# Two attention and expert layers on one core: context tiles normalised ahead, first expert weights loaded a stage sooner

## What was changed

- In `layer0_ffn` and `layer1_ffn` a `FirstExpert` holds the raw weights of the first dense expert. They are loaded in `moe_routes`, on the queue of SyncE; for layer 1 they are also split there.
- During routing of layer 0 the context tiles of batches 0 and 1 are loaded too, and `Ahead.normalise` normalises them on VectorE, in place, before its first product of the expert stage. The reciprocal root comes from an integer guess and three Newton steps.
- `layer1_keys_in` does the normalising of the four tiles of `res` only, and its jobs are reordered.
- The raw weights of the first routed expert are loaded during the first dense expert, those of the second dense expert during the routed blocks.

```diff
-def moe_routes(nc, io, res, ident, XH, Wt, tag, E, route, rows=None):
+def moe_routes(nc, io, res, ident, XH, Wt, tag, E, route, first, rows=None, beside=None):
                 sp.dma_start(gate[:, :, :], io[f"{tag}_gate"]).then_inc(gate_in, 16)
+                first.load(sp)
+                if beside:
+                    beside.load_inputs(sp)
                 r["sync"](sp)
...
+                first.low(pool)
...
+                first.high(act)
                 r["scalar"](act)
```

```diff
+class FirstExpert:
+    def high(self, act):
+        if self.split:
+            act.wait_ge(self.raw_gu_in, 16)
+            for m, (out, raw) in enumerate(self.pieces()):
+                if m == 1:
+                    act.wait_ge(self.raw_d_in, 16 * (2 if self.F % P else 1))
+                act.copy(out[:, HI, :], raw).then_inc(self.w_hi, 1)
+
+    def low(self, pool):
+        if self.split:
+            for m, (out, raw) in enumerate(self.pieces()):
+                pool.wait_ge(self.w_hi, m + 1)
+                pool.tensor_tensor(out[:, LO, :], raw, out[:, HI, :].bitcast(F32), ALU.subtract
+                                   ).then_inc(self.w_lo, 1)
```

```diff
 # moe_experts
-                load(0, True)
+                if loads:
+                    first.load(sp)
...
-                split(0, 0)
+                if loads or not first.split:
+                    split(0, 0)
...
+                beside.normalise(dve)
                 mult(0, 0, 0)
```

```diff
 # Ahead
+    def normalise(self, dve):
+        n, c = 2 * TPB, Counted(self.cstep)
+        tile = lambda i: self.cin[:, i // TPB, i % TPB, :]
+        step = lambda ins: dve.wait_ge(c.sem, c.done(ins))
+        for k in range(2):
+            dve.wait_ge(self.cin_s[k], 16 * TPB)
+        for i in range(n):
+            m = c.done(dve.bn_stats(self.st[:, i, :], tile(i)))
+        dve.wait_ge(c.sem, m)
+        for i in range(n):
+            m = c.done(dve.bn_aggr(self.mv[:, i, :], self.st[:, i, :]))
+        dve.wait_ge(c.sem, m)
+        step(dve.tensor_scalar(self.v[:, :], self.mv[:, :, 1], 1.0, EPS, ALU.mult, ALU.add))
+        step(dve.tensor_scalar(self.z[0][:, :].bitcast(mybir.dt.int32), self.v[:, :].bitcast(mybir.dt.int32), -0.5,
+                               GUESS, ALU.mult, ALU.add))
+        for r, (add, by) in enumerate(((-3.0, -0.5), (-3.0, -0.5), (-3.0, -0.5))):
+            z, z_next = self.z[r % 2], self.z[1 - r % 2]
+            step(dve.tensor_tensor(self.t[:, :], z[:, :], z[:, :], ALU.mult))
+            step(dve.tensor_tensor(self.t[:, :], self.t[:, :], self.v[:, :], ALU.mult))
+            step(dve.tensor_scalar(self.t[:, :], self.t[:, :], add, by, ALU.add, ALU.mult))
+            step(dve.tensor_tensor(z_next[:, :], z[:, :], self.t[:, :], ALU.mult))
+        for i in range(n):
+            c.done(dve.tensor_scalar(tile(i), tile(i), self.mv[:, i, 0:1], self.z[1][:, i:i + 1], ALU.subtract,
+                                     ALU.mult))
```

```diff
 # Dispatch.sync, beside the first dense expert of layer 1
+        self.load_routed(sp)
 # layer1_blocks
-                load(0)
                 load(1)
                 pool.wait_ge(w_lo, 3)
...
                     pool.wait_ge(w_lo, 3 * e + 3)
+                load_after(pool)
...
-                copy_x(0, 0)
                 act.wait_ge(w_in[0], 48)
-                for hi, lo, raw in pieces(0):
+                for n, (hi, lo, raw) in enumerate(pieces(0)):
                     act.copy(hi, raw).then_inc(w_hi, 1)
+                    if n == 0:
+                        copy_x(0, 0)
```

```diff
-JOBS = ((0, 0), (0, 1), (1, 0))
+JOBS = ((1, 0), (0, 0), (0, 1))
 # layer1_keys_in
-                sp.wait_ge(y_lo, NJ)
+                sp.wait_ge(y_lo, 1)
                 sp.dma_start(kv_d[1][:, :, :, 0:S], later[:, :, :, :].bitcast(F32)).then_inc(kv_out, 16)
...
-                for j in range(NJ):
-                    pe.wait_ge(xhat, TPB * (j + 1))
+                for j, (b, m) in enumerate(JOBS):
+                    if m:
+                        pe.wait_ge(xhat, TPB)
                     for t in range(TPB):
+                        tile = xh[:, t, :] if m else cin[:, b, t, :]
```

More of the change, by code:

```diff
@@ L540, in _, with weight_pieces, load_weights @@
                     for_batches(act, emit)
-def moe_routes(nc, io, res, ident, XH, Wt, tag, E, route, rows=None):
+def weight_pieces(F, Wgu, Wd, raw_gu, raw_d):
+    whole = F // P
+    yield Wgu[:, :, :], raw_gu[:, :]
+    if whole:
+        yield (Wd[:, :, 0:whole, :].rearrange("p a f d -> p a (f d)"),
+               raw_d[:, 0:whole, :].rearrange("p f d -> p (f d)"))
+    if F % P:
+        yield Wd[0:F % P, :, whole, :], raw_d[0:F % P, whole, :]
+def load_weights(sp, io, source, e, F, raw_gu, raw_d, raw_gu_in, raw_d_in):
+    whole = F // P
+    sp.dma_start(raw_gu[:, :], io[f"{source}_gu"][bass.ds(e, 1)].rearrange("a p n -> (a p) n")).then_inc(raw_gu_in, 16)
+    if whole:
+        sp.dma_start(raw_d[:, 0:whole, :], io[f"{source}_d"][bass.ds(e, 1), 0:whole * P].rearrange(
+            "a (f p) d -> p (a f) d", p=P)).then_inc(raw_d_in, 16)
+    if F % P:
+        sp.dma_start(raw_d[0:F % P, whole:whole + 1, :], io[f"{source}_d"][bass.ds(e, 1), whole * P:F].rearrange(
+            "a p d -> p a d")).then_inc(raw_d_in, 16)
@@ new lines, with __init__, pieces, load @@
+class FirstExpert:
+    def __init__(self, sb, sem, io, tag, source, e, F, split, raw=None):
+        self.io, self.source, self.e, self.F, self.split = io, source, e, F, split
+        NF = -(-F // P)
+        self.raw_gu, self.raw_d = raw or (sb(f"{tag}_raw_gu", [P, 2 * DC * F]), sb(f"{tag}_raw_d", [P, NF, D]))
+        if split:
+            self.Wgu = sb(f"{tag}_Wgu0", [P, 2, 2 * DC * F], F32R)
+            self.Wd = sb(f"{tag}_Wd0", [P, 2, NF, D], F32R)
+        self.raw_gu_in, self.raw_d_in, self.w_hi, self.w_lo = (
+            sem(f"{tag}_{n}") for n in ("raw_gu_in", "raw_d_in", "w_hi", "w_lo"))
+    def pieces(self):
+        return weight_pieces(self.F, self.Wgu, self.Wd, self.raw_gu, self.raw_d)
+    def load(self, sp):
+        load_weights(sp, self.io, self.source, self.e, self.F, self.raw_gu, self.raw_d, self.raw_gu_in, self.raw_d_in)
+    def high(self, act):
[11 more added lines that the diff above has]
+                                   ).then_inc(self.w_lo, 1)
@@ L754, in before_add, with load_inputs @@
         pass
+    def load_inputs(self, sp):
+        pass
+    def normalise(self, dve):
+        pass
     def at_end(self, pool):
@@ L766, in moe_experts @@
 def moe_experts(nc, io, res, ident, XH, Wt, tag, NX, F, source=None, skip=0, column=0, beside=Nothing(),
-                tokens_in=None):
+                tokens_in=None, first=None):
     source = source or tag
@@ L779, in moe_experts @@
         sb, ps, sem = scope(nc, ctx)
[L780 to L783, removed]
+        loads = first is None
+        first = first or FirstExpert(sb, sem, io, tag, source, skip, F, True)
+        raw_gu, raw_d = first.raw_gu, first.raw_d
+        raw_gu_in, raw_d_in, w_hi, w_lo = first.raw_gu_in, first.raw_d_in, first.w_hi, first.w_lo
+        Wgu, Wd = ([first.Wgu], [first.Wd]) if first.split else ([], [])
+        for k in range(len(Wgu), min(2, NX)):
+            Wgu.append(sb(f"{tag}_Wgu{k}", [P, 2, GU], F32R))
+            Wd.append(sb(f"{tag}_Wd{k}", [P, 2, NF, D], F32R))
         sl = sb(f"{tag}_sl", [P, 2, S])
@@ L790, in moe_experts @@
         pY = [ps(f"{tag}_pY{k}", [P, TPB, D]) for k in range(2)]
-        (raw_gu_in, raw_d_in, w_hi, w_lo, gu_done, silu_done, mult_done, hi_done, lo_done, d_done, added) = (
-            sem(f"{tag}_{n}") for n in ("raw_gu_in", "raw_d_in", "w_hi", "w_lo", "gu_done", "silu_done",
+        (gu_done, silu_done, mult_done, hi_done, lo_done, d_done, added) = (
+            sem(f"{tag}_{n}") for n in ("gu_done", "silu_done",
                                         "mult_done", "hi_done", "lo_done", "d_done", "added"))
@@ L797, in pieces @@
             k = e2 % 2
[L798 to L803, removed]
+            return weight_pieces(F, Wgu[k], Wd[k], raw_gu, raw_d)
         tail = NX % 2 or 2
@@ L821, in _ @@
             def _(sp):
[L822 to L833, removed]
-                load(0, True)
+                if loads:
+                    first.load(sp)
                 if NX > 1:
                     with sp.Fori(1, NX) as e:
-                        load(e)
+                        sp.wait_ge(w_lo, NW * e)
+                        load_weights(sp, io, source, e + skip, F, raw_gu, raw_d, raw_gu_in, raw_d_in)
                 beside.sync(sp, added, 2 * TPB)
@@ L984, in _ @@
                 for_units(dve, emit)
+GUESS = float(0x5F3759DF)
 class Ahead(Nothing):
@@ L1000, in __init__ @@
         self.out = [sem(f"w_out{k}") for k in range(2)]
+        n = 2 * TPB
+        self.st, self.mv, self.v = sb("c_cst", [P, n, 6]), sb("c_cmv", [P, n, 2]), sb("c_cv", [P, n])
+        self.t, self.z = sb("c_ct", [P, n]), [sb(f"c_cz{k}", [P, n]) for k in range(2)]
+        self.cstep = sem("c_cstep")
```

(114 more changed lines are left out.)

## What the kernel has to compute

```python
x = x + _L0_xattn_ref(_layernorm(x), ctx_1024, Wq, bq, Wk, bk, Wv, bv, Wo, bo, 16)   # 16 heads of 16
x = x + _L0_ffn_ref(_layernorm(x), ...)       # 16 experts of width 128, 4 per token, and a shared one
x = x + _L1_xattn_ref(ctx_1024, mask, _layernorm(x), gm, bm, gl, bl, Wq, Wk, Wv, Wo)  # 16 heads of 64
x = x + _L1_ffn_ref(_layernorm(x), ...)       # 8 experts of width 352, 2 per token, shared width 704

# second attention: keys and values come from context and tokens together
x = _layernorm(features, gm, bm)              # features: ctx_1024
lat = _layernorm(latents, gl, bl)
kv_input = jnp.concatenate([x, lat], axis=1)
k, v = kv_input @ Wk, kv_input @ Wv

# experts, both layers
g = silu(x @ w_gate[e]) * (x @ w_up[e])
y = sum over chosen e of weight[e] * (g @ w_down[e])
```

## Where the time went without the edit

| | |
|---|---|
| time, median of 3 runs | 3395.5 us (3389.04 to 3395.71) |
| profiled execution: its own time, span | 3391.4 us, 3389.7 us |
| mean granted TensorE clock | 0.956 |
| TensorE matmuls busy | 3139.7 us, 93% |
| VectorE, ScalarE, GpSimd busy | 65%, 40%, 49% |
| layer 0 experts: weight load issued, ScalarE's first cast, first matmul | 335.64, 338.40, 340.46 us |
| VectorE's idle time before its first product there | 10.37 us |
| routed blocks: first weight load issued, first gate matmul | 2965.8, 2976.5 us |
| the small matmuls on `ident` that the first cast also waits for there | 335.69 us, 1.19 us long |

### One profiled run, no edit

The page is one execution under the profiler, slowest core; times in us unless marked ns, Lnnn a source line. Parts: engine busy times, 40 slices in busy tenths (PEclk is TensorE's granted clock), DMA queues, the critical chain, the costliest instruction groups (busy, mean ns, idle before and its releaser), DMA issues. The chain is left out here.

```text
span 3389.7 us, 58855 instructions
## 1 busy us (share of the span) xinstructions
PE 3139.7 (93%) x18285; PEld 2303.0 (68%) x18286; DVE 2195.8 (65%) x5104; ACT 1343.8 (40%) x2058; POOL 1659.5 (49%) x1001
## 2 busy tenths in 40 slices
PE   5885999999879999999999999999999977889978
PEld 4655888888756666666666666666666656679966
DVE  5657555555657777777777777777776663245545
ACT  2332333333334444444444444444444432234422
POOL 5002333333236666666666666666666655770047
PEclk7995999999989999999999999999999977989999
DMA  4000000001111111212111112121111032342253
GB/s 114 1 0 5 17 12 14 9 14 59 75 57 63 63 63 38 78 47 81 38 63 62 64 37 83 42 84 35 66 63 50 11 110 83 129 157 71 73 179 104
DMA packets 118348, 204.62 MB, mean 60 GB/s; under 512 B 13792, under 2 KB 85544, under 8 KB 112432
## 3 DMA queue, kind: packets, MB, share of 16 engines
q1 hardware_dynamic: 105200, 173.30, 15.1%
q0 software_dynamic: 12992, 29.72, 3.0%
HBM read 141.28 MB, written 61.64 MB: 60 GB/s over the span
## 5 line engine op out<-in xcount | busy, mean ns | idle before, releaser
L2279 POOL TENSOR_TENSOR d_acc<-d_acc,d_pr 128x1024 f32<-128x1024 f32 x384 | 938.7, 2444 | 90.4 <-ACT d_pr L2133 59.6
L2133 ACT ACTIVATE d_pr<-d_p 128x1024 f32<-128x1024 f32 x512 | 487.9, 1027 | 242.1 <-PE d_p L2060 241.0
L1993 PE MATMUL d_pO<-d_pr,d_V 128*64 128x512 f32 x2048 | 473.0, 599 | 0.0
L2279 POOL TENSOR_TENSOR d_acc<-d_pr 128x1024 f32<-128x1024 f32 x64 | 153.5, 2398 | 624.4 <-ACT d_pr L2133 624.4
L2189 DVE TENSOR_REDUCE d_nm<-d_p 128x2 f32<-128x1024 f32 x256 | 304.5, 1222 | 94.9 <-PE d_p L2036 94.9
L940 POOL TENSOR_TENSOR e_hs<-e_hf,e_hs 128x512 fp32r<-128x512 f32 x136 | 175.9, 1294 | 364.9 <-ACT e_hs L915 364.9
L2184 DVE CUSTOM_DVE_ANT_0 d_biased<-d_p,d_masked 128x512 f32<-128x512 f32 x512 | 330.6, 688 | 27.9 <-issue 25.4
L1993 PEld LDWEIGHTS d_pO<-d_pr,d_V 128*64 128x64 f32 x2048 | 135.4, 136 | 261.5 <-issue 233.0
L970 DVE SCALAR_TENSOR_TENSOR res<-e_pY,m_Wt,res 128x256 f32<-128x256 f32 x544 | 225.8, 477 | 45.8 <-PE e_pY L876 45.0
L2200 DVE RECIPROCAL d_rb<-d_rb 128x128 f32<-128x128 f32 x256 | 224.6, 920 | 7.5 <-ACT d_rb L2126 7.5
L961 DVE TENSOR_TENSOR e_hf<-e_sl,e_pU 128x512 f32<-128x512 f32 x136 | 93.7, 689 | 207.7 <-ACT e_sl L912 207.7
(11 more groups left out here) (333 smaller groups left out, 5856.7 us busy)
## 6 DMA issues: line engine op xcount, KB each, us to landing
d_W<-w_split SPq DMA_DIRECT2D x30, 1536.0 KB, 6.9
d_masked<-mask_bias SPq DMA_DIRECT2D x64, 256.0 KB
kv_split<-d_parts SPq DMA_DIRECT2D x56, 256.0 KB, 5.2
d_kv<-kv_split SPq DMA_DIRECT2D x7, 2048.0 KB, 11.1
x_slots<-m_zeros SPq DMA_DIRECT2D x1, 9088.0 KB, 26.8
b_x<-x_slots SPq DMA_DIRECT2D x71, 128.0 KB, 2.0
y_slots<-b_y SPq DMA_DIRECT2D x71, 128.0 KB, 1.7
xh_split<-m_XH SPq DMA_DIRECT2D x8, 1024.0 KB, 4.4
```

The source lines that it names most:

```text
L1993: last = pe.matmul(pO[own[h], :], V[vb][:, s, par * P + h * HD1:par * P + (h + 1) * HD1], pr[:, s % PT, h, :], start=(s == 0), stop=(s == ...
L2133: act.activation(pr[:, n % PT, :, :], slot(st, what, n)[:, :, :], ACT.Exp).then_inc(exp_done, 1)
L2279: pool.tensor_tensor(acc[:, q, :, :], a, pr[:, s % PT, :, :], ALU.add).then_inc(acc_done, 1)
```

## On the chip

The edit saved 0.82% of the run time.

| | before | after |
|---|---|---|
| median of 4 runs each | 3392.38 us | 3363.24 us |
| ratio, 95% interval | | 0.9918 [0.9904, 0.9932] |
| profiled execution: its own time, span | 3391.4, 3389.7 us | 3365.9, 3364.3 us |
| mean granted TensorE clock | 0.956 | 0.959 |
| TensorE matmuls busy | 3139.7 us | 3140.4 us |

The change makes the kernel 29 us faster. TensorE does the same work in the same busy time; what went is its waiting. The two profiled spans differ by 25.4 us, and the two traces, cut at the same instructions, say where that is. Each time in the table is a difference of two start times, the last one of the span's end and a start; the first routing, 77.6 us in both, is left out.

The account below looks back on a forecast made before the run. TensorE, busy 93% of the span, bounds; its stage-start waits are on the path to the end. Savings of 11, 7.5, 6, 3 and 1 us, 28.5 together, off 3395.5 gave 3367, stated as 3366 us, range 3357 to 3374.

Parts of the forecast that it names:

- The keys stage: Short stage preparing the second attention's keys: four tiles left to normalise, store landing under later work, 11 us saved.
- the start of ScalarE's work: In the stage preparing the second attention's keys: ScalarE starts after 2.0 us of statistics plus a 0.2 us root.
- The three batches: In the stage preparing the second attention's keys: ScalarE takes three batches of about 2.5 us each, 7.7 us in the sum.
- the stage's end: In the stage preparing the second attention's keys: 1.5 us after the last low half, giving 931.4.
- The first dense expert: Layer 1, first dense expert's start: weight load and split move into the routing stage, 7.5 us saved.
- that ScalarE and GpSimd have room: Routing stage before the first dense expert: both engines can take its weight split there, part of 7.5 us saved.
- The routed blocks: Start of the routed blocks: first cast can start at once, later casts follow the first token transpose, 6 us saved.
- The second dense expert: Second dense expert's start: tokens no longer queue behind its weights, 3 us saved.
- a shorter way for the tokens: Second dense expert's token queue: without 1.4 us of issues and 1 MB ahead of the tokens, 3 us saved.
- The first layer's experts: Their start: casts about 1.5 us sooner, some 9.5 us of VectorE normalising in a 10.4 us wait, net 1 us.
- The rival, a lower granted clock: TensorE's granted clock falls from 0.956 to 0.945, adding 36 us, ending at 3402 us; chance of slower 0.02.

## Review

### Why the prediction came out right, and which steps did not

The kernel became 29 us faster (ratio 0.9918 [0.9904, 0.9932]), and the cause is the waits of TensorE at five stage starts: by the two traces they give back 29.5 us (10.3, 7.8, 6.2, 3.6 and 1.5). The prediction had taken 28.5 us off them and named 3366 us; 3363.24 were measured. Its base was 3395.5 us, the median of three, and the median of four is 3392.38; from that base the same sum gives 3363.9. With the context tiles alone normalised ahead, the kernel was 16 us faster (ratio 0.9952), with the weight loads alone 12 us (0.9963).

- The keys stage, forecast to lose 11 us with its store landing under later work: it lost 10.3, from 23.9 to 13.6 us. With the old order of jobs alone the stage took 19.7 us, so 6.1 us are the order and 4.2 the normalising taken out. The step that failed is the start of ScalarE's work: its table load (1.28 us) stood at the start of the stage before and is not in the sum; now it comes behind the wait for the variances, so ScalarE takes the first batch 3.5 us after the start, not 2.2 as forecast. The three batches (7.4 us, not 7.7) and the stage's end (1.2 us, not 1.5) made up for 0.6 of it.
- The first dense expert, forecast at 7.5 us: 7.8. The step that failed is its condition, that ScalarE and GpSimd have room for the split in the routing stage. GpSimd has room, but VectorE pays for it: beside the subtractions, three of its operations took 1.50, 1.08 and 0.82 us in place of 0.42, 0.59 and 0.60, and the routing 1.8 us more, so the net is 6.0 us. With the split back in the expert's stage and only the load early, these operations had their old lengths. The Trainium skill, SBUF — State Buffer, section "Who interferes with whom", says that a VectorE instruction with two inputs in SBUF contends with a GpSimd instruction that reads SBUF. The trace agrees: the three have two such inputs, and the reduce between them, with one, stayed at 0.42 us.
- The routed blocks, forecast at 6 us: 6.2. With the tokens taken first again the first gate matmul came 2.3 us later, so the load is worth 3.9. Behind it, each fourth block of the loop takes about 4.1 us where it took 4.0 before, by the stores of the results, some 2 us in the stage. That showed in all five kernels that load these weights early and in none of the three that don't; its cause was not tried.
- The second dense expert, forecast at 3 us: 3.6. The reason given, a shorter way for the tokens, holds: their transfer leaves 1.4 us sooner after the stage's start and takes near 5.6 us (an estimate from the landings of the next two) in place of 7.96. But it is one of two waits that had to shorten. GpSimd's subtraction (3.15 us) ended 0.4 us before the tokens landed; now it ends 0.2 us after them, so a still faster transfer would give nothing. The rest of the stage then took 1.8 us more, 1.0 of it in the second six matmuls (2.76 us in place of 1.78), still at half clock.
- The first layer's experts, forecast at a net 1 us with the normalising in VectorE's wait: 1.5. Without the early loads the normalising cost nothing (13.7 us up to the first down matmul against 13.6), with them it is the longer one: VectorE took the first product at 346.67, when it was done normalising, and the activation had been ready since 346.02. The stage's start took 12.1 us against 11.3 with the weight loads alone. Shorten one of two parallel waits, and the other shows.
- Not in the prediction at all: 4.0 us in the second attention, which the change does not touch. The kernel before with ten idle VectorE instructions in front of that stage, and nothing else, was as fast there (1818.5 us against 1822.9) and faster as a whole (0.9988 [0.9979, 0.9998]). Against it stand losses that were not foreseen either: 1.8 us in the second routing, 1.6 us in the blocks, 1.8 in the second dense expert's rest, and 1.8 of drift in the first attention. That the total fits so closely is in part luck: in the two traces these and some smaller ones leave a net loss of 4.1 us, and the medians, 29.1 us apart, come from runs that spread over 6.7 and 6.1 us.
- The rival, a lower granted clock, did not come: it was 0.959 against 0.956.

### What to carry to other kernels

At the start of a stage, look for what the wait hangs on and move that, load and split alike, into the stage before; put the job whose result has to travel first. Before a GpSimd operation is moved into a "free" stretch, look at what VectorE does beside it: operations that read two tiles of SBUF are slowed, reduces are not. And before a gain of a few microseconds is put down to a change, compare the stages that it does not touch: a shift of ten instructions moved this kernel by 0.12%, and one of those stages by 4.4 us.

### What the runs showed of the hardware

- The place of an engine's instructions in a long loop can cost time. VectorE stood up to 1.8 us just after the jump back to the start of its loop with nothing to wait for, 8.5 us in six such waits, and ten instructions ahead of the loop took that away, with 110 packets of instruction loading in place of 116 and four in place of five behind each jump. The Trainium skill, Runtime: NRT & Kernel Launch, section "Instruction fetch mechanics", says that a taken branch to a place outside the two blocks held makes the engine wait for a load. The runs agree: six jumps are taken and six waits follow, each with its packets, and none follows the seventh pass, which runs on. Why ten instructions save a packet, no run here shows.
- TensorE's clock changed level at other moments in the same code. In a stretch of the first attention that is the same in both kernels the granted clock was 0.85 before and 0.70 after, with 1.8 us more; the two levels are 2.4 and 1.2 GHz. The windows, us, TensorE busy (instructions), granted clock, share and rate of the DMAs; before, then after:

```profile
235.00:258.00 23.00, 12.76 (x40) 0.85 0.00 0
```

```profile
235.00:258.00 23.00, 14.73 (x41) 0.70 0.00 0
```

At each of the five stage starts the first 2.9 us of matmuls ran at a granted clock of 0.50, with the wait shortened or not. At the second dense expert TensorE had stood idle for 8.35 us before and 4.73 after the change; the first six matmuls take 2.90 us in both kernels, and the like of them 1.5 to 1.6 us later on.
- A ScalarE table load can stand on either side of a wait. In the keys stage before, it ran at 918.78, while the variances were not ready until 920.84; in the changed kernel it came at 921.96, behind that wait, and its 1.28 us came on top. What decides it, no run here shows.
